# Edge ends gathered into the resident feature tiles instead of two slots

## What was changed

The gathers write into XS and XD themselves, at the tile's own place, and count on a semaphore for each tile. TensorE transposes from there, and ScalarE writes the transposed tile back to the same place. The wait for a free slot is gone. The work list is now in halves of a tile (sources, then destinations), and the first 5 halves are issued in the setup block (32 gathers, where 24 were), the others in the stage. The setup's scratch, which lay in XS, moves to the work tiles. TensorE's program for this stage is unrolled over the 25 tiles.

```diff
-        def gather_ends(pool, s):
-            for buf, look in ((GA, src_i), (GB, dst_i)):
-                for j in filled(s):
-                    pool.indirect_dma_start(buf[:, s % 2, j * D:(j + 1) * D], None, a["x"],
-                                            bass.IndirectOffsetOnAxis(ap=look[:, s * 8 + j:s * 8 + j + 1], axis=0)
-                                            ).then_inc(SA(f"gathered{s % 2}"), 16)
+        def gather_ends(pool, s, buf, look):
+            for j in filled(s):
+                pool.indirect_dma_start(buf[:, s * HW + j * D:s * HW + (j + 1) * D], None, a["x"],
+                                        bass.IndirectOffsetOnAxis(ap=look[:, s * 8 + j:s * 8 + j + 1], axis=0)
+                                        ).then_inc(SA(f"ends_tile{s}"), 16)
+
+        EARLY = 5
+        ends_order = [(s, buf, look) for s in range(NS) for buf, look in ((XS, src_i), (XD, dst_i))]
...
-        wl = XS[:, 1024:2048]
-        wl2 = XS[:, 2048:3072]
+        wl = work[:, 5120:6144]
+        wl2 = work[:, 6144:7168]
...
-                for buf in (GA, GB):
-                    pool.memset(buf[:, 0, :], 0.0).then_inc(S("pads"), 1)
-                pool.wait_ge(S("pads"), 2)
+                for buf in (XS[:, 0:filled(0)[0] * D], XD[:, 0:filled(0)[0] * D], GA[:, 0, :]):
+                    pool.memset(buf, 0.0).then_inc(S("pads"), 1)
+                pool.wait_ge(S("pads"), 3)
                 pool.wait_ge(S("index_ready"), 1)
-                for s in range(2):
-                    gather_ends(pool, s)
+                for s, buf, look in ends_order[:EARLY]:
+                    gather_ends(pool, s, buf, look)
...
-                for s in range(2, NS):
-                    pool.wait_ge(SA(f"slot_free{s % 2}"), s // 2)
-                    gather_ends(pool, s)
+                for s, buf, look in ends_order[EARLY:]:
+                    gather_ends(pool, s, buf, look)
...
-                    pe.wait_ge(T("gathered"), landed(par, k, 2))
+                    pe.wait_ge(SA(f"ends_tile{s}"), 32 * len(filled(s)))
...
-                    transpose4(pe, ends_bank(par, 0), GA[:, par, :])
-                    transpose4(pe, ends_bank(par, 1), GB[:, par, :]).then_inc(T("ends_fm"), 1)
+                    transpose4(pe, ends_bank(par, 0), at(XS, s))
+                    transpose4(pe, ends_bank(par, 1), at(XD, s)).then_inc(T("ends_fm"), 1)
...
-                    pe.wait_ge(T("ends_fm"), k)
-                    pe.sem_inc(T("slot_free"), 1)
...
-                pipelined(pe, SA, None, edge, lookup)
+                pipelined(pe, SA, None, edge, lookup, unrolled=True)
```

More of the change, by code:

```diff
@@ L275, in build, with landed @@
         LACK = 16 * (8 - len(filled(0)))
-        def landed(par, k, passes=1):
-            return (k * 128 - (LACK if par == 0 else 0)) * passes
+        def landed(par, k):
+            return k * 128 - (LACK if par == 0 else 0)
         def first_col(s):
             return PAD if is_tile(s, 0) else 0
-        def gather_ends(pool, s):
-            for buf, look in ((GA, src_i), (GB, dst_i)):
-                for j in filled(s):
-                    pool.indirect_dma_start(buf[:, s % 2, j * D:(j + 1) * D], None, a["x"],
-                                            bass.IndirectOffsetOnAxis(ap=look[:, s * 8 + j:s * 8 + j + 1], axis=0)
-                                            ).then_inc(SA(f"gathered{s % 2}"), 16)
+        def gather_ends(pool, s, buf, look):
[5 more added lines that the diff above has]
+        ends_order = [(s, buf, look) for s in range(NS) for buf, look in ((XS, src_i), (XD, dst_i))]
         S, SA = Sems("su_"), Sems("a_")
-        wl = XS[:, 1024:2048]
-        wl2 = XS[:, 2048:3072]
+        wl = work[:, 5120:6144]
+        wl2 = work[:, 6144:7168]
         Wsb, Att, Wfc_n, Blk, Wed, We2, Wm, Asum = (wl[:, 0:256], wl[:, 256:768], wl[0:64, 768:896], wl[0:64, 900:906],
@@ L300, in build @@
         sml = small[:, 0, :]
-        before, grow, rest = XS[:, 0:RC].bitcast(I32), XS[:, 256:256 + RC], XS[:, 512:512 + RC]
-        in_order, start_of, both_ends = XS[:, 768:768 + RC].bitcast(I32), XS[:, 1000:1001].bitcast(I32), XS[:, 1002:1004].bitcast(I32)
+        wl3 = work[:, 4096:5120]
+        before, grow, rest = wl3[:, 0:RC].bitcast(I32), wl3[:, 256:256 + RC], wl3[:, 512:512 + RC]
+        in_order, start_of, both_ends = wl3[:, 768:768 + RC].bitcast(I32), wl3[:, 1000:1001].bitcast(I32), wl3[:, 1002:1004].bitcast(I32)
         src_le = t_i[:, :].bitcast(F32)
```

## The program it belongs to

```python
def L0(h, proj_cosim, W_ffn, b_ffn, src, dst):
    h_src, h_dst = h[src], h[dst]
    scale = norm(h_src) * norm(h_dst) + 1e-06
    cosim = relu((h_src * h_dst / scale) @ proj_cosim)
    gate = exp(clip(cosim.sum(-1, keepdims=True), -5.0, 5.0))
    src_diff = segment_sum(h_src - h_dst, dst, n_nodes)
    h_diff = segment_sum(src_diff[src] * gate, dst, n_nodes)
    return relu(h_diff @ W_ffn.T + b_ffn)

x = layernorm(x + L0(x, ...))
x = layernorm(x + L1(x, edge_attr_2, ...))   # attention with moments, segment softmax and sum
x = layernorm(x + L2(x, ...))                # four-head attention with self loops
x = layernorm(x + L3(x, ...))                # edge MLP, segment max
```

## The kernel as it stood

| | us |
|---|---|
| time, median of 3 runs | 2402.7 (2401.75 to 2412.96) |
| the profiled execution, own time | 2410.96 |
| its span in the profile | 2409.2 |
| PE / PE weight load busy | 1300.1 / 806.8 |
| DVE / ACT / POOL busy | 1533.4 / 777.8 / 1397.2 |
| gathers into GA and GB at L288, busy | 202.2 and 208.7, 196 of each |

### Its profile

One profiled execution on the slowest core, in us unless ns is written; L12 is line 12 of the kernel. 1 busy time (PEld: TensorE's weight loads), 2 busy tenths in 40 slices (PEclk: granted clock), 3 DMA queues, 4 the chain that ended last, 5 costly groups with the idle time before them and its releaser, 6 DMA issues. The chain is left out here.

```text
span 2409.2 us, 24865 instructions
## 1 busy us (share of the span) xinstructions
PE 1300.1 (54%) x5938; PEld 806.8 (33%) x5938; DVE 1533.4 (64%) x3306; ACT 777.8 (32%) x1610; POOL 1397.2 (58%) x1383
## 2 busy tenths in 40 slices
PE   2333333332766758888388677751999355555000
PEld 1332333321444434444155545430444132233000
DVE  3766676667676757777567578767898855555000
ACT  1232222221565645666122355540333011111000
POOL 5777777772777747777000477750000477777776
PEclk9566556556888889999699899985999677777555
DMA  5433433342222223333011244430010111100000
GB/s 180 129 100 101 115 116 90 110 115 70 60 76 68 77 67 102 101 102 97 20 44 50 85 131 129 133 103 19 30 38 34 32 26 26 26 22 19 22 22 20
DMA packets 120838, 174.99 MB, mean 73 GB/s; under 512 B 36432, under 2 KB 42788, under 8 KB 120772
## 3 DMA queue, kind: packets, MB, share of 16 engines
q1 hardware_dynamic: 75268, 130.08, 15.9%
q0 software_dynamic: 43904, 43.81, 9.3%
q10 hardware_dynamic: 1600, 0.33, 0.1%
HBM read 88.59 MB, written 86.74 MB: 73 GB/s over the span
## 5 line engine op out<-in xcount | busy, mean ns | idle before, releaser
L497 POOL DMA_INDIRECT GA<-table,look_i x588 | 596.9, 1015 | 427.0 <-PEq L1600 183.5
L1753 POOL DMA_INDIRECT XS<-table,look_i x196 | 193.4, 986 | 342.3 <-SPq L1748 282.9
L503 PE MATMUL P<-ident,GA 128*128 128x128 f32 x400 | 78.8, 330 | 340.3 <-DMA GB<-in_x,dst_i 271.4
L288 POOL DMA_INDIRECT GA<-in_x,src_i x196 | 202.2, 1031 | 85.3 <-issue 64.3
L288 POOL DMA_INDIRECT GB<-in_x,dst_i x196 | 208.7, 1065 | 59.8 <-issue 59.8
L1759 POOL DMA_INDIRECT out_x<-XS,seg_i x196 | 192.9, 984 | 62.4 <-issue 62.4
L570 ACT ACTIVATE work<-P 128x512 f32<-128x512 f32 x100 | 59.4, 594 | 417.6 <-PE P L536 326.0
L536 PE MATMUL P<-center,work 128*128 128x128 f32 x600 | 110.5, 341 | 130.8 <-DVE work L1809 123.6
L503 PEld LDWEIGHTS P<-ident,GA 128*128 128x128 f32 x400 | 52.7, 166 | 361.4 <-issue 262.6
L646 PE MATMUL P<-center,work 128*128 128x128 f32 x880 | 138.8, 306 | 62.2 <-ACT work L689 32.3
L646 PEld LDWEIGHTS P<-center,work 128*128 128x128 f32 x880 | 120.0, 210 | 126.6 <-issue 61.0
(11 more groups left out here) (365 smaller groups left out, 3447.3 us busy)
## 6 DMA issues: line engine op xcount, KB each, us to landing
table<-work SPq DMA_DIRECT2D x175, 256.0 KB, 2.3
XN<-in_x SPq DMA_DIRECT2D x98, 256.0 KB, 2.8
out_x<-work SPq DMA_DIRECT2D x85, 256.0 KB, 2.4
GA<-table,look_i POOLq DMA_INDIRECT x588
XN<-in_src_pad SPq DMA_DIRECT2D x13, 512.0 KB, 5.4
cols<-in_dst_halo SPq DMA_DIRECT2D x50, 128.5 KB, 4.8
table<-XN SPq DMA_DIRECT2D x1, 6400.0 KB
src_wide<-in_src_pad SPq DMA_DIRECT2D x12, 512.0 KB, 5.1
```

The lines of the kernel that those rows point to most:

```text
L288: pool.indirect_dma_start(buf[:, s % 2, j * D:(j + 1) * D], None, a["x"], bass.IndirectOffsetOnAxis(ap=look[:, s * 8 + j:s * 8 + j + 1], a ...
L497: pool.indirect_dma_start(GA[:, par, j * D:(j + 1) * D], None, table_k, bass.IndirectOffsetOnAxis(ap=look[:, s * 8 + j:s * 8 + j + 1], axis=0)
L503: ins = pe.transpose(dst[:, q * 128:(q + 1) * 128], src[:, q * 128:(q + 1) * 128], ident[:, :])
L1753: pool.indirect_dma_start(XS[:, s * HW + j * D:s * HW + (j + 1) * D], None, table[3], bass.IndirectOffsetOnAxis(ap=look_i[:, s * 8 + j:s * ...
```

## A guess before measuring

The prediction took POOL's issuing of gathers to bound the first edge stage: 4.1 us of earlier start plus 10.7 us for eight gathers made 14.8 us, less about 1 us for semaphores, about 14 us, giving 2388.5 us (range 2381 to 2398).

## Timing with the edit

The edit saved 0.58% of the run time.

The changed kernel takes 2393.25 us (median of 7 runs, 2384.32 to 2396.3), the kernel before 2405.27 us in the runs beside it (2401.75 to 2412.96). The ratio is 0.9942, with a 95% interval of 0.9926 to 0.9958: 14.0 us less by the ratio (0.0058 x 2405.27), 12.0 by the medians. The predicted 2388.5 us, with 2381 to 2398, holds it. The profiled execution took 2391.07 us, with a span of 2389.2; before they were 2410.96 and 2409.2. These two executions lie 20 us apart, more than the medians do, so no sum over the two traces is the size of the effect.

What follows compares the result with a forecast made beforehand.

Steps and rivals of the forecast that it cites:

- The stage is bound by POOL's issuing of gathers.: First edge stage: POOL issues 45 gathers in 60 us, one every 1.33 us; an earlier gather moves every later stage.
- 25 more semaphores cost about 1 us to clear (a guess).: At the edge stage's end: about 1 us taken off the 14.8 us gain for clearing them.
- POOL's one wait of 17.8 us for a free slot is what the change can win.: At the first slot reuse, between the 24th and 25th gathers: POOL waited only once, the change's possible gain.
- The setup doesn't grow, so POOL resumes 4.1 us earlier.: Setup's end: early gathers end near 45.7, before VectorE's last operation at 47.17; POOL goes on near 49.4, 4.1 us earlier.
- Eight gathers in the setup save 10.7 us.: Edge stage: eight gathers fewer remain there, at 1.33 us each, 10.7 us.
- The removal of the waits for each tile brings nothing, and TensorE's unrolled program hides.: Edge stage: later per-tile waits cost nothing; unrolled TensorE should hide in its waits of 11.8 us a tile.
- The way to a time that is not shorter: gathers spread over XS and XD are issued more slowly.: Edge stage: at 1.38 instead of 1.33 us, 360 gathers lose 18 us, about 2406 us; slower by over 0.5%: chance 0.07.
- the sum of 14 us: Whole forecast gain: 14.8 us from earlier start and eight fewer gathers, less about 1 us for semaphores.
- Its two gains, the earlier start and the eight gathers: Edge stage: start 4.1 us earlier and eight gathers shorter, 10.7 us; 14.8 us in all.

## Looking back

### Why the prediction came out right, and where its reasons were wrong

The kernel became 14 us faster (0.9942, 0.9926 to 0.9958), as much as was forecast, but the largest part that the runs can tell apart came from something the forecast had entered as a loss. **The main cause is that each tile's gathers now count on a semaphore of their own.** With that alone in the kernel before (two slots, the wait for a free slot and the 24 gathers of the setup kept, TensorE's program unrolled) the time was 0.9964 of before (0.9953 to 0.9975), 8.7 us; unrolling TensorE's program by itself gave 1.0014. The counterpart, gathers into the resident tiles that count on two shared semaphores, with that wait kept, took 1.0000 (0.9988 to 1.0012).

Point by point:

- *The stage is bound by POOL's issuing of gathers.* Right. With 48 gathers put into the setup, TensorE entered the stage at 71.44 us instead of 50.98, and the stage's last gather started at 534.54, beside 530.92 and 534.94 in two traces of the change; the time was 0.9936 of before.
- *25 more semaphores cost about 1 us to clear (a guess).* This is the step that failed. They gain 8.7 us, whatever clearing them costs included. The trace shows part of how: with two shared semaphores POOL pauses about 2 us before its 138th, 250th and 362nd gather, in all three kernels of that kind; in none of the six with a semaphore for each tile does it pause longer than 0.3 us between two gathers. In the kernel before the pauses were idle time put down to "issue", longest 2.1 us, in 64.3 us of short ones, and the forecast passed over it. They come to 5 us there (three times 2.0 less the usual 0.3), and to 6.6 us where the gathers go into the resident tiles on two shared semaphores; the rest of the 8.7 us, whose interval is 6 to 11, isn't placed in a trace.
- *POOL's one wait of 17.8 us for a free slot is what the change can win.* Overrated. Put back in full, beside tiles with semaphores of their own, it left 0.9961 of before; a wait in its place that never holds POOL left 0.9957, 0.4 us less by the medians; without any wait and with the same 24 early gathers the time was 0.9946, and the intervals overlap.
- *The setup doesn't grow, so POOL resumes 4.1 us earlier.* Wrong in part: it resumed 1.95 us earlier. The last of the 32 early gathers ended at 45.90, before VectorE's last operation ended at 47.20, but TensorE entered the stage only at 50.98, where with 24 early gathers it did at 48.79. With 48 of them, the last one ended at 66.08 and TensorE entered at 71.44. So in these two kernels the next block starts about 5 us after POOL's last gather (45.90 to 50.98, 66.08 to 71.44), later than VectorE's end would have it.
- *Eight gathers in the setup save 10.7 us.* In the traces right for the stage: with 24 early gathers instead of 32 the last gather started 7.5 to 11.5 us later. On the clock it was less, 0.9946 against 0.9942 and 0.9922 in two measurements of the change, 1 to 6 us, and the intervals do not tell them apart.
- *The removal of the waits for each tile brings nothing, and TensorE's unrolled program hides.* Both right: a wait that never holds gave 0.9957, no wait 0.9946, within their intervals, and unrolling gave 1.0014.
- *The way to a time that is not shorter: gathers spread over XS and XD are issued more slowly.* It didn't come: at the same semaphores, tiles and slots took the same time (0.9961 and 0.9964 with one for each tile, 1.0000 and 1.0014 with two).

So the sum of 14 us was met by luck. Its two gains, the earlier start and the eight gathers, 14.8 us together, left 5 to 10 us on the clock: from 0.9964, with the semaphores alone, to 0.9942 and 0.9922 in two measurements of the change (the interval of the first, 0.9926 to 0.9958, overlaps that of 0.9964). The term entered as a loss of 1 us brought 8.7 and made up for that. In the two traces, before and after, the stage's last gather even started 26.4 us earlier, of which 10 us were lost again in a later stage, the third pass of gathers from a table. These are its first and last gather in the kernel before,

```profile
1351.36 1.59 POOL L497 DMA_INDIRECT GA<-table,look_i  x1 [183.52 <-PEq L1600]
...
1608.75 0.96 POOL L497 DMA_INDIRECT GA<-table,look_i  x1 [0.30 <-issue]
```

and in the changed one:

```profile
1321.71 1.59 POOL L500 DMA_INDIRECT GA<-table,look_i  x1 [183.27 <-PEq L1600]
...
1589.34 0.96 POOL L500 DMA_INDIRECT GA<-table,look_i  x1 [0.30 <-issue]
```

They lie 257.4 and 267.6 us apart. The same pass took 261.5 us in the second trace of the change and 259.5 to 267.3 in the other experiments, so this loss goes with the execution at least as much as with the change. Whether a part of it is the change's is open.

### What to carry to other kernels

Where a stage is bound by the issue of many small DMAs, as here, look at the longest, not only the mean, of the idle gaps that are put down to "issue", and try a semaphore for each tile before anything else is rebuilt: here that was two lines, beside the unrolling of TensorE's program, which by itself gained nothing. A change that bundles a new place, a new count and a new order needs the parts taken one by one, even where its time comes out as forecast. And the length of a wait in the profile isn't its price: 17.8 us of waiting, put back in full, cost less than could be told on the clock.

### What the runs showed of the hardware

**Shared semaphores.** The pauses come every 112 gathers, seven tiles, in all three kernels whose edge gathers count on two semaphores. In all ten traces the last stage has one as well: its 196 scatters all count on one semaphore, and the 114th waits 3.0 us (the 138th gather of the edge stage, too, is the 114th after the 24 of the setup), while the 196 gathers ahead of them, with a semaphore for each tile, show no such gap. The rows of the kernel before:

```profile
2290.63 0.97 POOL L1759 DMA_INDIRECT out_x<-XS,seg_i  x1 [0.30 <-issue]
2294.59 0.98 POOL L1759 DMA_INDIRECT out_x<-XS,seg_i  x1 [2.99 <-issue]
```

Three passes of 196 gathers from a table, which count on two semaphores too, show no pause, so sharing alone isn't enough for one. What POOL does in the pause isn't shown. The Trainium skill, DMA: Bandwidth & Descriptors, section "Rules for kernel authors", says to dedicate one semaphore to a DMA. These runs agree as far as they go that way: with the up to 16 gathers of a tile still on one semaphore, but no longer all 392 on two, the kernel took 0.9964 of its time.

**Gathers that stretch.** POOL is busy with a gather of the edge stage for 0.94 us, and for up to 1.82 us at certain times in the changed kernel, whose timeline shows:

```profile
55.23 0.69 DVE L999 TENSOR_TENSOR MORE<-cols 128x512 uint8<-128x512 int32 x1
...
55.35 1.38 POOL L287 DMA_INDIRECT XD<-in_x,dst_i  x1 [0.30 <-issue]
56.06 0.69 DVE L1004 TENSOR_TENSOR work<-XS,XD 128x512 f32<-128x512 f32 x1
...
56.79 1.28 DVE L523 TENSOR_TENSOR_SCAN work<-SAME,car,work 128x512 f32<-128x512 uint8 x1
57.03 1.79 POOL L287 DMA_INDIRECT XD<-in_x,dst_i  x1 [0.30 <-issue]
...
68.12 0.94 POOL L287 DMA_INDIRECT XS<-in_x,src_i  x1 [0.31 <-issue]
...
68.12 0.42 DVE L1042 SCALAR_TENSOR_TENSOR work<-P,src_f,unit_row 128x200 bf16<-128x200 f32 x1
```

Beside a comparison and a subtraction, and beside a scan, which each read two tensors from SBUF, the gathers take 1.38 and 1.79 us; beside an operation that reads its tile from PSUM, 0.94. So it is over the whole stage: of the changed kernel's 360 gathers there 147 run beside an operation that reads two tensors from SBUF, and 90 of these take over 1.0 us; of the other 213 none does. In the kernel before it is 112 of 150, and none of 218. Over the stage the time above 0.945 us a gather adds up to 40.4 us in the kernel before and to 30.3 and 34.0 us in two traces of the change; in the pass of 257.4 and 267.6 us above it is 13.8 and 23.7 us, which is the difference between them. How gathers and VectorE's operations fall on each other changes from one execution to the next, and with it the time of a stage: between two traces of the changed kernel by 3.7 us here and by 5.7 us in that pass (23.7 and 18.0 us), a good part of what this change is worth. The Trainium skill, GPSIMD Engine Reference, section 1 "Specifications", says that GpSimd shares its SBUF interfaces with VectorE, with contention where VectorE reads two SBUF inputs; the trace agrees, with the 1.79 us beside the scan.
